# Moving the key/value stage's evacuations from VectorE to ScalarE, and its key-norm step to the end of each chunk

### What does this kernel compute?

```python
xn = _layernorm(x, axis=-1)
q = xn @ Wq + bq                  # 16 heads of 128
k = xn @ Wk + bk                  # 4 key heads of 128
v = xn @ Wv + bv                  # 4 value heads of 128
q, k = _rope(q, k, t)             # ROPE_BASE 1e6
attn = softmax(causal(q @ k.T / sqrt(128))) @ v
x = x + (attn @ Wo + bo) + _qlinear(_silu(_qlinear(xn, wq_gate, s_gate)) * _qlinear(xn, wq_up, s_up), wq_down, s_down)
# _qlinear: weights are integers 0..255, W = (wq - 128) * scale; HID = 5632
```

### What does the change do?

In the key/value stage these move from DVE to ACT: the evacuations of the transposes (xnT) and of the selected columns (xot), the K bias add (now an activation with a bias column), and the V evacuations. The V bias is added on PE by one more matmul of a row of ones with the bias row, so that ACT only copies. The square of the keys moves to ACT too, into a tile that holds all four heads (sqkb); the norm matmuls and their maxima, once for each head in the K part, now come after the chunk's V matmuls, two heads at a time. The causal mask of the attention stage is stored as bf16 and no longer as f32. Two unused constants are dropped.

```diff
-                wait("vector", sPE, tmm)
+                wait("scalar", sPE, tmm)
                 if r > 0 and jj == 0 and dtg == 0:
-                    wait("vector", sPE, kv_last_mm)
-                ev = runi("vector", "tensor_copy",
+                    wait("scalar", sPE, kv_last_mm)
+                ev = runi("scalar", "copy",
                           out=xnT3[:, dtg * 4:(dtg + 1) * 4, jj * 128:(jj + 1) * 128],
                           in_=BK[tb].rearrange("p (a c) -> p a c", a=4))
...
-            sev = runi("vector", "tensor_copy",
+            sev = runi("scalar", "copy",
                        out=xot3[rb][:, :, jj * 32:(jj + 1) * 32],
...
-            wait("vector", sPE, kmm)
-            wait("vector", sS, kpb_prev)
-            pbv = runi("vector", "tensor_scalar", out=rp_a[:], in0=BK[kb],
-                       scalar1=bks[:, g:g + 1], scalar2=None, op0=ALU.add)
-            bank_free[kb] = (sV, pbv)
-            wait("scalar", sV, pbv)
+            wait("scalar", sPE, kmm)
+            wait("scalar", sV, kpb_prev)
+            pa = runi("scalar", "activation", out=rp_a[:], in_=BK[kb],
+                      func=AF.Identity, bias=bks[:, g:g + 1])
+            bank_free[kb] = (sS, pa)
+            wait("scalar", sS, pa)
             run("scalar", "copy", out=rp_b[0:64, :], in_=rp_a[64:128, :])
             pb = runi("scalar", "copy", out=rp_b[64:128, :], in_=rp_a[0:64, :])
...
-            sq = runi("vector", "tensor_tensor", out=sqk[:], in0=ktst[g % 2][:],
-                      in1=ktst[g % 2][:], op=ALU.mult)
...
-            wait("tensor", sV, sq)
-            wait("tensor", sV, row_used)
-            sqk_used = mm(P[0:1, 3584:4096], ones_bf[:], sqk[:],
-                          start=True, stop=True, inc=True)
-            wait("vector", sPE, sqk_used)
-            rmx = runi("vector", "reduce_max", out=tn[0:1, 0:1],
-                       in_=P[0:1, 3584:4096], axis=AX.X)
-            wait("vector", sV, rmx)
-            row_used = runi("vector", "tensor_tensor", out=mk2[0:1, g:g + 1],
-                            in0=mk2[0:1, g:g + 1], in1=tn[0:1, 0:1], op=ALU.max)
+            wait("scalar", sV, kdone[g])
+            ktsq[g % 2] = runi("scalar", "activation",
+                               out=sqkb[:, g * 512:(g + 1) * 512],
+                               in_=ktst[g % 2][:], func=AF.Square)
...
             for dt in range(16):
-                vmm = mm(BK[vb], xnT3[:, dt, t4 * 128:(t4 + 1) * 128],
-                         wkv3[:, dt, 512:1024],
-                         start=(dt == 0), stop=(dt == 15), inc=(dt == 15))
-            wait("vector", sPE, vmm)
+                mm(BK[vb], xnT3[:, dt, t4 * 128:(t4 + 1) * 128],
+                   wkv3[:, dt, 512:1024], start=(dt == 0), stop=False)
+            vmm = mm(BK[vb], ones1r[:], bvr_bf[:], start=False, stop=True, inc=True)
+            wait("scalar", sPE, vmm)
...
-                vev = runi("vector", "tensor_tensor",
+                vev = runi("scalar", "copy",
                            out=vst[rb][:, g * 516 + t4 * 129: g * 516 + t4 * 129 + 128],
-                           in0=BK[vb][:, g * 128:(g + 1) * 128],
-                           in1=bvb[:, g * 128:(g + 1) * 128], op=ALU.add)
-            bank_free[vb] = (sV, vev)
+                           in_=BK[vb][:, g * 128:(g + 1) * 128])
+            bank_free[vb] = (sS, vev)
...
+        for half in range(2):
+            g0, g1 = 2 * half, 2 * half + 1
+            wait("tensor", sS, sq_all)
+            wait("tensor", sV, row_used)
...
+            mm(P[0:1, 3072:3584], ones_bf[:], sqkb[:, g0 * 512:(g0 + 1) * 512],
+               start=True, stop=True)
+            rs = mm(P[0:1, 3584:4096], ones_bf[:], sqkb[:, g1 * 512:(g1 + 1) * 512],
+                    start=True, stop=True, inc=True)
+            wait("vector", sPE, rs)
+            run("vector", "reduce_max", out=tn[0:1, 0:1],
+                in_=P[0:1, 3072:3584], axis=AX.X)
+            rmx = runi("vector", "reduce_max", out=tn[0:1, 1:2],
+                       in_=P[0:1, 3584:4096], axis=AX.X)
+            wait("vector", sV, rmx)
+            run("vector", "tensor_tensor", out=mk2[0:1, g0:g0 + 1],
+                in0=mk2[0:1, g0:g0 + 1], in1=tn[0:1, 0:1], op=ALU.max)
+            row_used = runi("vector", "tensor_tensor", out=mk2[0:1, g1:g1 + 1],
+                            in0=mk2[0:1, g1:g1 + 1], in1=tn[0:1, 1:2], op=ALU.max)
+            bank_free[6] = (sV, row_used)
```

More of the change, by code:

```diff
@@ L2 @@
 import math
+import ml_dtypes
 import numpy as np
@@ L56, in build_program @@
     qsin_in = nc.dram_tensor("qsin", [128, OWN], F32, kind="ExternalInput").ap()
-    masks_in = nc.dram_tensor("masks", [128, 512], F32, kind="ExternalInput").ap()
+    masks_in = nc.dram_tensor("masks", [128, 512], BF16, kind="ExternalInput").ap()
     ident_in = nc.dram_tensor("ident", [128, 128], F32, kind="ExternalInput").ap()
@@ L92, in fp_ @@
         return ap
-    masks = fp_("masks_s", [128, 512], F32, 2048)
+    masks = fp_("masks_s", [128, 512], BF16, 1024)
     bvb = fp_("bvb", [128, 512], F32, 2048)
@@ L105, in build_program @@
     ccol = fp_("ccol", [128, 16], F32, 64)
-    gu128 = fp_("gu128", [128, 8], F32, 32)
     ident_f = fp_("ident_f", [128, 128], F32, 512)
@@ L112, in build_program @@
     negr_bf = fp_("negr_bf", [1, 128], BF16, 256)
-    p128r_bf = fp_("p128r_bf", [1, 128], BF16, 256)
     m128n = fp_("m128n", [1, 128], BF16, 256)
+    ones1r = fp_("ones1r", [1, 128], BF16, 256)
+    bvr_bf = fp_("bvr_bf", [1, 512], BF16, 1024)
     xrow = fp_("xrow", [1, 1024], F32, 4096)
@@ L127, in build_program @@
     FL = FP
-    assert FL - F0 <= 13312, FL - F0
+    assert FL - F0 <= 13824, FL - F0
     xnb = [at(f"xnb{i}", A0 + 4096 * i, [128, D], BF16) for i in range(2)]
@@ L135, in build_program @@
     vst = [at(f"vst{i}", A0 + 57344 + 4160 * i, [128, 4 * 516], BF16) for i in range(2)]
-    sqk = at("sqk", A0 + 65664, [128, 512], BF16)
+    sqkb = at("sqkb", A0 + 65664, [128, 2048], BF16)
     xnT = at("xnT", B0_, [128, 16 * 512], BF16)
@@ L288, in build_program @@
     run("vector", "memset", negr_bf[:], -1.0)
-    run("vector", "memset", p128r_bf[:], 128.0)
     run("vector", "memset", m128n[:], -128.0)
+    run("vector", "memset", ones1r[:], 1.0)
+    runi("vector", "tensor_copy", out=bvr_bf[:], in_=bvb[0:1, :])
     run("vector", "memset", eps_c[:], LN_EPS)
@@ L317, in build_program @@
     ktst_sp = [0, 0]
+    ktsq = [0, 0]
     vst_sp = [0, 0]
@@ L320, in build_program @@
     tbl_used = [0, 0]
-    sqk_used = 0
     row_used = 0
     kv_last_mm = 0
-    kdone_prev = 0
     kpb_prev = 0
+    kdone = [0, 0, 0, 0]
     for r in range(NCH):
@@ L392, in build_program @@
                              start=(k == 0), stop=(k == 3), inc=(k == 3))
-                wait("vector", sPE, tmm)
+                wait("scalar", sPE, tmm)
                 if r > 0 and jj == 0 and dtg == 0:
-                    wait("vector", sPE, kv_last_mm)
-                ev = runi("vector", "tensor_copy",
+                    wait("scalar", sPE, kv_last_mm)
+                ev = runi("scalar", "copy",
                           out=xnT3[:, dtg * 4:(dtg + 1) * 4, jj * 128:(jj + 1) * 128],
                           in_=BK[tb].rearrange("p (a c) -> p a c", a=4))
-                bank_free[tb] = (sV, ev)
+                bank_free[tb] = (sS, ev)
             pe_wait_bank(6)
@@ L406, in build_program @@
             xnb_free[ib] = smm
-            wait("vector", sPE, smm)
+            wait("scalar", sPE, smm)
             if jj == 0:
-                wait("vector", sXOT[rb], xot_sp[rb])
-            sev = runi("vector", "tensor_copy",
+                wait("scalar", sXOT[rb], xot_sp[rb])
+            sev = runi("scalar", "copy",
                        out=xot3[rb][:, :, jj * 32:(jj + 1) * 32],
                        in_=BK[6].rearrange("p (a c) -> p a c", a=16))
-            bank_free[6] = (sV, sev)
-        xnT_evac = sV.cnt
-        wait("gpsimd", sV, xnT_evac)
+            bank_free[6] = (sS, sev)
+        xnT_evac = sS.cnt
+        wait("gpsimd", sS, xnT_evac)
         xot_sp[rb] = dma("gpsimd", sXOT[rb], xo_pv[:, :, r * 128:(r + 1) * 128],
                          xot3[rb][:, :, :])
-        wait("tensor", sV, xnT_evac)
+        wait("tensor", sS, xnT_evac)
         for g in range(4):
@@ L427, in build_program @@
                          start=(dt == 0), stop=(dt == 15), inc=(dt == 15))
-            wait("vector", sPE, kmm)
-            wait("vector", sS, kpb_prev)
-            pbv = runi("vector", "tensor_scalar", out=rp_a[:], in0=BK[kb],
-                       scalar1=bks[:, g:g + 1], scalar2=None, op0=ALU.add)
-            bank_free[kb] = (sV, pbv)
-            wait("scalar", sV, pbv)
+            wait("scalar", sPE, kmm)
[4 more added lines that the diff above has]
+            wait("scalar", sS, pa)
             run("scalar", "copy", out=rp_b[0:64, :], in_=rp_a[64:128, :])
             pb = runi("scalar", "copy", out=rp_b[64:128, :], in_=rp_a[0:64, :])
```

(61 more changed lines are left out.)

### What does the profiler show before the change?

One profiled execution on the slowest core, in us unless ns is written; L12 is line 12 of the kernel. 1 busy time (PEld: TensorE's weight loads), 2 busy tenths in 40 slices (PEclk: granted clock), 3 DMA queues, 4 the chain that ended last, 5 costly groups with the idle time before them and its releaser, 6 DMA issues.

```text
span 7880.5 us, 82450 instructions; the slowest of 8 cores (7838.0 to 7880.5 us)
## 1 busy us (share of the span) xinstructions
PE 4925.4 (63%) x29504; PEld 2490.4 (32%) x29504; DVE 2298.0 (29%) x4914; ACT 1911.5 (24%) x2851; POOL 211.0 (3%) x372
## 2 busy tenths in 40 slices
PE   2344444445788889788888944466774446677555
PEld 1122212222333357433335721133442113344222
DVE  3555455453111112211112223322111333211233
ACT  0111111111111100011110001256773116777300
POOL 0000000000000000000000000000000000000000
PEclk9666666667888899888889967778997777889778
DMA  2111111111000001200001130000003000000255
GB/s 89 63 63 50 50 63 60 46 56 59 24 26 26 24 29 55 65 24 24 24 24 37 53 126 22 13 8 5 5 4 99 22 11 1 1 1 1 77 150 141
DMA packets 147691, 339.58 MB, mean 43 GB/s; under 512 B 18400, under 2 KB 57440, under 8 KB 137568
## 3 DMA queue, kind: packets, MB, share of 16 engines
q1 hardware_dynamic: 105600, 216.71, 8.9%
q10 hardware_dynamic: 20448, 54.60, 2.6%
q0 software_dynamic: 21248, 63.00, 2.2%
HBM read 271.26 MB, written 62.98 MB: 42 GB/s over the span
## 4 chain that ended last, share of the span: by engine, by line
PE 50%; DVE 20%; ACT 13%; DMA 8%; issue 8%; DVEq 1%; SPq 0%; ACTq 0%; POOL 0%; POOLq 0%
PE P L259 44%; ACT ptb L239 9%; PE P L253 6%; DMA out<-ost 2%; DVE s1c L239 2%; DMA wof<-wo 2%; DMA wqf<-wq 2%; DMA ff_scr<-dst 1%; DVE P L239 1%; DVE wgbx L239 1%; DVE xnT L239 1%; DVE wubx L239 1%; DVE xnb L239 1%; DVE attb L239 1%; ACT fgo L239 1%
## 5 line engine op out<-in xcount | busy, mean ns | idle before, releaser
L239 ACT ACTIVATE ptb<-P,ccol 128x1024 bf16<-128x1024 f32 (+3 forms) x1664 | 1291.2, 816 | 563.3 <-PE P L253 355.9
L259 PE MATMUL P<-xnf,wgbx 128*128 128x512 bf16 x2816 | 808.2, 452 | 361.8 <-DVE wubx L239 361.8
L259 PE MATMUL P<-vh,ptb 128*128 128x129 bf16 x7424 | 662.1, 227 | 436.7 <-ACT ptb L239 423.8
L259 PEld LDWEIGHTS P<-vh,ptb 128*128 128x128 bf16 x7424 | 467.5, 100 | 961.1 <-issue 959.7
L259 PE MATMUL P<-wdbx,guT 128*128 128x257 bf16 x5344 | 666.8, 283 | 70.9 <-DVE dst L239 66.0
L239 DVE TENSOR_TENSOR P<-P,masks_s 128x128 f32<-128x128 f32 x1024 | 254.8, 295 | 1370.6 <-PE P L253 1369.3
L259 PE MATMUL P<-xnf,wubx 128*128 128x512 bf16 x2816 | 638.4, 380 | 0.0
L259 PEld LDWEIGHTS P<-wdbx,guT 128*128 128x128 bf16 x5344 | 535.5, 101 | 169.4 <-issue 88.5
L239 DVE TENSOR_TENSOR guT<-fgo,fgo 128x512 bf16<-128x512 f32 x176 | 121.9, 692 | 1580.3 <-ACT fgo L239 1580.3
L259 PE MATMUL P<-ident_bf,xnb 128*128 128x128 bf16 x768 | 119.2, 301 | 720.5 <-DVE xnb L239 685.4
L259 PEld LDWEIGHTS P<-xnf,wgbx 128*128 128x128 bf16 x2816 | 302.8, 112 | 826.9 <-issue 634.9
(11 more groups left out here) (119 smaller groups left out, 4392.4 us busy)
## 6 DMA issues: line engine op xcount, KB each, us to landing
xb<-x_full SPq DMA_DIRECT2D x64, 1024.0 KB, 4.8
wg<-wg SPq DMA_DIRECT2D x88, 256.0 KB, 2.6
wu<-wu SPq DMA_DIRECT2D x88, 256.0 KB, 3.0
wd<-wd SPq DMA_DIRECT2D x176, 128.0 KB, 2.1
ff_scr<-dst POOLq DMA_DIRECT2D x128, 128.0 KB, 2.2
xnq<-xo_scr SPq DMA_DIRECT2D x8, 2048.0 KB, 7.6
wqf<-wq SPq DMA_DIRECT2D x32, 512.0 KB, 4.9
xo<-x_own ACTq DMA_DIRECT2D x64, 256.0 KB, 4.5
```

The lines of the kernel that those rows point to most:

```text
L239: getattr(e, m)(*aa, **kk).then_inc(s.h, 1))
L259: e.matmul(out=o, lhsT=l, rhs=r, start=st, stop=sp, skip_group_check=sk))
```

### How long did it take before?

| | us |
|---|---|
| median of 2 timed runs | 7949.19 (7860.0 and 8038.39) |
| the profiled execution | 7882.07 |
| its span on the slowest core (core 6) | 7880.5 |
| busy PE / DVE / ACT on that core | 4925.4 / 2298.0 / 1911.5 |

### What happened to the run time?

Faster: a run takes 5.4% less time than it did.

The changed kernel takes 7510.31 us (median of 11 runs, 7413.98 to 7721.75) against 7903.45 us for the kernel before (median of 10, 7860.0 to 8259.86): a ratio of 0.9456, 95% interval 0.9401 to 0.951. Some executions show a die at a lower granted clock and a longer time; the ratios leave those out, and traces are read on cores whose key/value stage shows none of it. The profiled execution's slowest core is core 4, with a span of 7450.4 us.

A forecast was written before the change was run, and what follows sets the result against it. A serial loop between engines, no single busy engine, was taken to pace the key/value stage; 16 chunks x 24 us, about 385 us, off some 7870 us gave 7490 us, range 7400 to 7610.

The forecast's parts named there:

- K and V, forecast at 36 us a chunk: Key/value stage, each chunk: K and V matmuls run nearly unbroken, V ending near 36 us instead of 61.7, saving some 25.
- the first head's 16 matmuls: K part of a chunk: the first head takes about 6 us, the other heads 3.5 each, before ACT limits.
- ACT was free of the four heads: K part of a chunk: ACT becomes the limit at some 5 us a head, clearing four heads at about 27 us.
- The four bias matmuls: V part of a chunk: the extra matmuls adding V's bias on PE were to cost under 1 us.
- The clock, on which the forecast leaned: K and V matmuls: nearly unbroken, like a dense stretch of V at clock 1.00, 0.215 us for each matmul.
- The way to no gain: PE's clock stays at 0.50 through K and V: 128 matmuls take 55 us, total about 7830; within 2% given 0.07.
- The norm part, forecast as cancelling: Norm part of a chunk: about 1.4 us gained on three tiles cancels about 4.3 us of first-tile delay from moved maxima.
- What was counted as nothing: Attention stage: storing the causal mask as bf16 was counted as no gain.

### Why was the prediction right?

**The main cause.** It is the removal of a wait from PE's queue. In the kernel before, a norm matmul that waited for the square of its head stood ahead of the next head's matmuls: 348.9 us of PE idle time over 64 heads, and about 21.8 us of the 46.5 us that the K part of a chunk took. With the norm step moved behind V alone, and every evacuation left on VectorE, the key/value stage ended 381.2 us earlier on core 0; the whole change moved that end by 463.1 us. That run's ratio was 0.9537 against 0.9456 for the whole change. MATMULs "start and complete in program order" (the Trainium skill, "PSUM — Partial Sum Buffer", section "Engine vs sequencer instructions"). The trace agrees: in the kernel before, the next head's matmuls began at 824.80, right behind the norm matmul that had waited 5.66 us and started at 824.28.

**The time.** The forecast was 7490 us in a range of 7400 to 7610; the median was 7510.31 us. The sum behind it took 385 us off, 24 us for each of 16 chunks; on core 5 the mean chunk lost 28.7 us, 26.2 in K and V and 2.5 in the norm part, and the stage ended 468.3 us earlier. That 7490 lies so near the median is therefore partly luck: a ratio of 0.9456 takes 428 us off the 7870 us from which the forecast started.

**K and V, forecast at 36 us a chunk where they took 61.7.** They took 35.4 us in the chunk read here. The parts of this forecast held too: the first head's 16 matmuls ended 5.0 us after their start (forecast about 6), ACT was free of the four heads after 25.1 us (about 27), and V's third tile waited 2.9 us for ACT. An activation with bias from PSUM took 0.67 to 0.69 us (forecast 0.69). The four bias matmuls that carry V's bias on PE cost 1.6 us a chunk (3.86 us for a V tile where it was 3.45), where the forecast had under 1.

**The clock, on which the forecast leaned.** The way to no gain was a clock that stays at 0.50 through K and V. It did not: the granted clock, a mean over its two levels of 1.2 and 2.4 GHz, was 0.89 in K and 0.92 in V, where K with the stalls had 0.72. Filling the stalls with 24 useless matmuls a head, so that the waits stayed and only PE's activity changed, ended the stage 134.2 us earlier on core 0. So some 134 us come with the clock alone; in the changed kernel K's matmuls gained 7.4 us in the chunk read here, some 118 us over 16 by this estimate. The stalls as time are worth more than twice that: 348.9 us of idle time became 29.6. The Trainium skill ("TensorE: Matmul & The Clock Gate", section "What's actually happening") says "the default state is throttled, and activity releases the throttle". The filled run agrees, 15 matmuls after a filled wait taking 3.41 us, where two such groups in a chunk of the kernel before took 4.79 and 6.15 us.

**The norm part, forecast as cancelling.** This is the term that was mis-sized: nothing was forecast, and it shrank by 1.9 us in the chunk read here and by 2.5 us in the mean, some 40 us over the stage. The forecast put 1.4 us gained on each of three row tiles, because DVE sums the next tile while ACT evacuates, against 4.3 us lost in the first tile, where the maxima, moved behind V, hold up DVE's first sum. The mechanism is as forecast. A tile gained 1.65 us (12.45 to 10.80 us from one tile's sum to the next): DVE's sum of 2.27 us no longer stands behind the evacuations, and DVE instead waits 2.34 us for ACT's squares, which stand there now. Some 0.5 us of the 1.65, by an estimate from five evacuations a tile, comes from a 128x512 bank taking 588 ns on ACT where it took 687 ns on VectorE. The maxima cost 3.7 us (the next sum 4.6 us after V's end, 0.9 us before). With the evacuations moved alone and the stall kept, the norm part fell from 51.3 to 43.5 us and the stage ended 110.0 us earlier on core 5: the smaller half of the change. The estimate by the Trainium skill ("VectorE: DVE Perf Modes", section "The TRN2 errata — SBUF-src ops pay a fixed extra latency per instruction"), 172 + 512 cycles at 1.2 GHz for ScalarE and 120 + 512 at 0.96 GHz for VectorE, is 570 and 658 ns; the measured 588 and 687 ns agree within 5%.

**What was counted as nothing.** The mask in bf16 changed nothing: its add kept a mean of 295 ns. The stages behind the key/value stage gave nothing either: core 0's span fell by 443.4 us, less than the 463.1 us of the stage.

### What carries over to other kernels?

When a small matmul on PE waits for another engine's result, look at what stands behind it in PE's queue: the wait is paid by all of that. Move the small matmul to where its input has long been ready before moving work between engines; the order alone was worth 381 us here and the moved evacuations 110 us. Price such a stall with the slower matmuls that follow it, since filling the same waits with useless work gave back 134 us. Ask, too, what the moved step now stands ahead of: behind V, the maxima hold up DVE's first sum for the next chunk.

### What did the runs show that was not expected?

A short wait in the V part sometimes costs more than itself. After the changed kernel's wait of 2.90 us, 15 V matmuls took 5.30 us, and the window from there held a clock of 0.69, where such a group otherwise took 3.40 to 3.63 us. With the norm step moved alone, one chunk had a wait of 3.44 us there and the next 14 matmuls took 3.40 us, so the length of the wait does not decide it by itself. Over the stage, the V matmuls had means of about 400 ns in the changed kernel (cores 0 to 5) and of 388 to 402 ns with the norm step moved alone (all cores), against 379 ns with the stalls filled. Which chunks pay and why was not tried.

The two halves of the change take something from each other. With the evacuations moved and the maxima left in K, DVE summed the next chunk's first tile while V still ran, and the norm part took 43.5 us; in the changed kernel, where the maxima stand ahead of that sum, it took 48.8 us (core 5, means). The 5.3 us a chunk, some 80 us over the stage, might be had by a place for the maxima behind that sum; no run tried it.
